# Attention heads gathered through DRAM, maxima split on GpSimd, and a rearranged expert stage

## What was changed

Each unit's heads go to DRAM in four DMAs, and each batch's come back in two: values on one 128-row tile, sums on another, both already in the layout that the projection needs (the rows of `wo` are reordered to match). VectorE takes reciprocals of the sums and GpSimd multiplies. The heads' and the batch's transposes on TensorE, and the division on VectorE, are gone. GpSimd splits the maxima, and their transpose stands one step later. The steps of projections, routing and sending are moved; scaling and sending are cut in smaller pieces. The pads after the experts' rows are written once before the last batch's rows, 640 rows each rather than 128. Results of blocks use eight buffers rather than four, their DRAM layout is contiguous for each partition, and they are loaded on two queues.

```diff
+        heads_dram = nc.dram_tensor("heads_dram", (NB, VR * H, T), F32, kind="Internal").ap()
...
+            def save_heads(u):
+                b, hg = divmod(u, NHG)
+                sp.wait_ge(heads_copied, u + 1)
+                by_head = heads_dram[b].rearrange("(r h) t -> h r t", h=H)
+                for a in range(HG):
+                    sp.dma_start(by_head[HG * hg + a], heads_sb[a * AUG:a * AUG + VR, u % 2, :]).then_inc(heads_saved[u % 2], 16)
+            def load_heads(b):
+                for k in range(2):
+                    sp.wait_ge(heads_saved[k], 16 * HG * NHG // 2 * (b + 1))
+                if b:
+                    sp.wait_ge(attn_ready, b)
+                for k in range(2):
+                    sp.dma_start(gathered[:, k, :], heads_dram[b, k * P:(k + 1) * P, :]).then_inc(gathered_loaded, 16)
+            def gather_heads(u):
+                save_heads(u)
+                if u % NHG == NHG - 1:
+                    load_heads(u // NHG)
             for u in range(NU):
                 load_shift(u)
+                if u >= 2:
+                    gather_heads(u - 2)
...
+            def pad(e):
+                sp.wait_ge(rows_counted, 1)
+                row = sp.value_load(free_row[0:1, e:e + 1], min_val=e * REGION, max_val=(e + 1) * REGION - PADS)
+                sp.dma_start(rows_dram[ds(row, PADS), :], c_pad).then_inc(pad_saved, 16)
...
+            for e in range(NE):
+                pad(e)
+            gather_heads(NU - 2)
             for n in range(4):
                 load_block(n)
+            gather_heads(NU - 1)
...
+            for b in (0, 2):
+                load_results(sp, b)
...
+            def apply_sums(b):
+                pool.wait_ge(inverted, b + 1)
...
+                nc.gpsimd.tensor_tensor(attnT[:], gathered[:, 0, :], gathered[:, 1, :], ALU.mult).then_inc(attn_ready, 1)
...
+                if m == QT * (NB - 1):
+                    pool.wait_ge(pad_saved, 16 * (NE + 1))
...
-            def normalise_heads(u):
+            def invert_sums(b):
+                dve.wait_ge(gathered_loaded, 16 * 2 * (b + 1))
+                nc.vector.reciprocal(gathered[:, 1, :], gathered[:, 1, :]).then_inc(inverted, 1)
...
-            def split_maxima(u):    # VectorE; the same four operations are now GpSimd's
...
-            def turn_heads(u):
-            def turn_attn(b):
             def out_project(b):
+                pe.wait_ge(attn_ready, b + 1)
...
+SHIFT_LATER = 1
-    at = [(4 * (u + 1), "shift", u) for u in range(NU)] + [(4 * (u + 3) + 2, "heads", u) for u in range(NU - 1)]
+    at = [(4 * (u + 1) + SHIFT_LATER, "shift", u) for u in range(NU)]
...
-    chain = ("attn", "out", "norm2", "turn", "logits", "gate exp", "choose", "scale", "ranks")
-    for b, when in ((0, (27, 29, 31, 33, 35, 36, 37, 38, 39)), (1, (43, 45, 47, 49, 50, 51, 52, 53, 54)),
-                    (2, (59, 60, 61, 63, 64, 65, 65, 66, 67))):
+    chain = ("attn", "out", "norm2", "turn", "logits", "gate exp", "choose", "pick", "scale", "scale others", "ranks")
+    for b, when, sent in ((0, (28, 29, 30, 33, 34, 35, 36, 37, 38, 38, 39), (40, 41, 42, 44)),
+                          (1, (44, 45, 46, 49, 50, 51, 52, 53, 54, 54, 55), (56, 57, 58, 60)),
+                          (2, (60, 61, 62, 63, 64, 64, 64, 65, 65, 65, 66), (66, 67, 67, 68))):
```

More of the change, by code:

```diff
@@ L51 @@
 EARLY = (2 * (NB - 1) * T - NE * (P - 1)) // P // 4 * 4
+PADS = T + P
 NBLK = (2 * NB * T + NE * (P - 1)) // P
@@ L54 @@
 LATE_ROOM = LATE + -LATE % 4
+YRING = 8
 ROW = E + 1
@@ L75, in weights @@
             [np.asarray(w_down).T, by_dimension(wk_up).reshape(L, 2 * E), np.asarray(wv_up)], 1)),
-        "l_wo": np.ascontiguousarray(np.asarray(wo)),
+        "l_wo": np.ascontiguousarray(np.asarray(wo).reshape(H, D, E).transpose(1, 0, 2).reshape(E, E)),
         "l_gate": np.ascontiguousarray(np.asarray(gate_w).T),
@@ L144, in build_block @@
         heads_sb = sb("heads_sb", [P, 2, T])
-        attn = sb("attn", [P, QT, E])
+        gathered = sb("gathered", [P, 2, T])
         attnT = sb("attnT", [P, T])
@@ L210, in build_block @@
         hidT = of_block_area(2, HP)
-        y_rows = of_block_area(4, E)
-        where = of_block_area(4, 1).bitcast(U32)
+        y_rows = of_block_area(YRING, E)
+        where = of_block_area(YRING, 1).bitcast(U32)
         ps_a = ps("ps_a", [P, 2, T])
@@ L257, in build_block @@
         hidT_ps, hidT_copied, down_done, y_ready = sem("hidT_ps"), sem("hidT_copied"), sem("down_done"), sem("y_ready")
-        y_sent = [sem(f"y_sent{k}") for k in range(4)]
+        y_sent = [sem(f"y_sent{k}") for k in range(YRING)]
         y_loaded = [sem(f"y_loaded{b}") for b in range(NB)]
@@ L276, in chain_parts, with load_results @@
             return parts[:, b % 2, 1 if c < 2 else c % 2]
+        y_tok = y_dram.rearrange("(k p t) e -> p k t e", k=2, t=NT)
+        def load_results(queue, b):
+            if b < 2:
+                for k in range(YRING):
+                    queue.wait_ge(y_sent[k], 16 * len(range(k, NBLK, YRING)))
+            queue.dma_start(y_sb[:, :, tiles(b), :], y_tok[:, :, tiles(b), :]).then_inc(y_loaded[b], 16)
         @block.sync
@@ L352, in _ @@
                         sp.dma_start(dst, src).then_inc(r_loaded, 16)
[L354 to L358, removed]
-            def load_block(n):
[L361 to L367, removed]
+            def pad(e):
+                sp.wait_ge(rows_counted, 1)
+                row = sp.value_load(free_row[0:1, e:e + 1], min_val=e * REGION, max_val=(e + 1) * REGION - PADS)
+                sp.dma_start(rows_dram[ds(row, PADS), :], c_pad).then_inc(pad_saved, 16)
+            def load_block(n):
+                if n in FIRST_OF_TABLE:
+                    i = FIRST_OF_TABLE.index(n)
+                    sp.wait_ge(table_ready, 2 * i + 1)
+                    sp.wait_ge(rows_sent, 16 * 2 * QT * (NB - 1 + i))
                 if n >= 4:
@@ L435, in take_part1, with split_maxima @@
                 nc.gpsimd.tensor_tensor(chain_parts(c)[:, 2], rest, chain_parts(c)[:, 1], ALU.subtract).then_inc(part2_done, 1)
[L437 to L440, removed]
+            def split_maxima(u):
+                own, done = negmax[:, u % 2], 4 * u
+                pool.wait_ge(max_read, NM * (u + 1))
+                if u:
+                    pool.wait_ge(bank_filled, filled("shift", u - 1))
+                nc.gpsimd.tensor_copy(shift[:, 0], own).then_inc(shift_step, 1)
+                pool.wait_ge(shift_step, done + 1)
+                nc.gpsimd.tensor_tensor(shift_rest[:], own, shift[:, 0], ALU.subtract).then_inc(shift_step, 1)
+                pool.wait_ge(shift_step, done + 2)
+                nc.gpsimd.tensor_copy(shift[:, 1], shift_rest[:]).then_inc(shift_step, 1)
+                pool.wait_ge(shift_step, done + 3)
+                nc.gpsimd.tensor_tensor(shift[:, 2], shift_rest[:], shift[:, 1], ALU.subtract).then_inc(shift_step, 1)
+                pool.wait_ge(shift_step, done + 4)
+            def apply_sums(b):
+                pool.wait_ge(inverted, b + 1)
+                if b:
+                    pool.wait_ge(bank_filled, filled("out", b - 1))
+                nc.gpsimd.tensor_tensor(attnT[:], gathered[:, 0, :], gathered[:, 1, :], ALU.mult).then_inc(attn_ready, 1)
             def second_deviation(b):
@@ L453, in second_norm, with send_rows @@
                                             ALU.subtract, ALU.mult).then_inc(xn2_ready, 1)
-            def send_rows(b):
+            def send_rows(m):
+                b, j = divmod(m, QT)
                 pool.wait_ge(place_ready, b + 1)
[L457 to L462, removed]
+                if m == QT * (NB - 1):
+                    pool.wait_ge(pad_saved, 16 * (NE + 1))
+                for k in range(2):
+                    pool.wait_ge(rows_ready, 2 * m + k + 1)
+                    nc.gpsimd.indirect_dma_start(
+                        out=rows_dram, out_offset=bass.IndirectOffsetOnAxis(ap=place[:, k, j:j + 1], axis=0),
+                        in_=rows[:, k, j, :], in_offset=None).then_inc(rows_sent, 16)
             deviation(0)
             deviation(1)
-            split(0)
+            add_products(0)
+            take_part0(0)
+            take_part1(0)
             v_rows = v_aug[:, :, 0:QT * H * VR].rearrange("p s (n r) -> p s n r", r=VR)
@@ L469, in _ @@
             nc.gpsimd.memset(v_aug[:, :, QT * H * VR:], 0.0).then_inc(aug_filled, 1)
[L470 to L480, removed]
+            add_products(1)
+            take_part0(1)
+            take_part1(1)
+            for what, n in STEPS:
+                if what == "stats":
+                    normalise(n)
+                elif what == "project" and n % 2:
+                    add_products(n // 2 - 2)
+                elif what == "round0":
+                    take_part0(n)
+                elif what == "round1":
+                    take_part1(n)
+                elif what == "split":
+                    split_maxima(n)
```

(144 more changed lines are left out.)

87 lines of the change are left out of this document (17 added, 70 removed).

## The program it belongs to

```python
q, k, v = (x @ wq), (x @ w_down @ wk_up), (x @ w_down @ wv_up)   # of the normalised x; q and k rotated
scores = where(page[k] <= page[q], q @ k.T / sqrt(8), min)
x = x + (softmax(scores) @ v).reshape(B, T, E) @ wo
s = softmax(norm(x) @ gate_w.T); sel = top_k(s + expert_bias, 2)
routed = norm(x)[token] * s[token, sel]                          # sorted by expert
x = x + sum over the two experts of (silu(routed @ w1[e]) * (routed @ w3[e])) @ w2[e]
```

## Where the time went without the edit

| what | before |
|---|---|
| time, median of 3 runs | 398.72 us (395.68 to 402.63) |
| profiled execution, its own time | 397.14 us |
| its span | 395.0 us |
| busy: TensorE, VectorE, ScalarE, GpSimd | 300.1, 234.4, 163.6, 116.0 us |
| TensorE, 90 to 130 us (attention) | 35.38 of 40 us, granted clock 0.99 |
| TensorE, 230 to 262 us (end of attention) | 26.89 of 32 us, granted clock 0.79 |
| TensorE, 320 to 360 us (expert blocks) | 40 of 40 us, granted clock 1.00 |
| TensorE, 380 to 395 us (results) | 0 of 15 us |

### One profiled run, no edit

One profiled execution on the slowest core, in us unless ns is written; L12 is line 12 of the kernel. 1 busy time (PEld: TensorE's weight loads), 2 busy tenths in 40 slices (PEclk: granted clock), 3 DMA queues, 4 the chain that ended last, 5 costly groups with the idle time before them and its releaser, 6 DMA issues.

```text
span 395.0 us, 6388 instructions
## 1 busy us (share of the span) xinstructions
PE 300.1 (76%) x1884; PEld 166.5 (42%) x1884; DVE 234.4 (59%) x705; ACT 163.6 (41%) x329; POOL 116.0 (29%) x124
## 2 busy tenths in 40 slices
PE   3764256978889896798858888869968699999920
PEld 1331022324435442344423343226845578778710
DVE  4549186678777888778786874613457133433405
ACT  1101000545447564465563655735652245444400
POOL 1413041135023410254002440430416444434420
PEclk9968556779999999899978996687997899999975
DMA  7024835321023113177000700011213322122028
GB/s 222 32 83 146 233 135 157 91 59 43 32 92 121 44 43 91 37 199 257 10 2 15 189 1 3 28 42 26 53 37 76 86 55 56 47 62 63 20 72 247
DMA packets 28888, 32.65 MB, mean 83 GB/s; under 512 B 4986, under 2 KB 26621, under 8 KB 28127
## 3 DMA queue, kind: packets, MB, share of 16 engines
q1 hardware_dynamic: 20936, 22.69, 20.1%
q10 hardware_dynamic: 5648, 5.34, 4.9%
q0 software_dynamic: 2272, 4.22, 3.3%
HBM read 23.64 MB, written 9.46 MB: 84 GB/s over the span
## 4 chain that ended last, share of the span: by engine, by line
PE 51%; DVE 20%; SPq 9%; DMA 9%; issue 6%; POOL 3%; ACT 1%; ACTq 1%; POOLq 0%; DVEq 0%
PE ps_b L1151 11%; DVE negmax L699 8%; PE ps_o L1063 7%; PE ps_a L1024 7%; PE ps_b L1047 6%; PE ps_a L1168 6%; SPq L304 4%; PE ps_a L1162 3%; DMA k_dram<-parts 2%; POOL rows_dram L460 2%; DMA stack<-shiftT 2%; PE ps_m L1071 2%; PE ps_m L992 2%; PE ps_b L988 2%; SPq L298 2%
## 5 line engine op out<-in xcount | busy, mean ns | idle before, releaser
L699 DVE TENSOR_REDUCE negmax<-ps_a 128x1 f32<-128x512 f32 (+3 forms) x176 | 108.3, 640 | 27.7 <-PE ps_a L1024 25.8
L540 ACT ACTIVATE work<-ps_b 128x1024 f32<-128x1024 f32 (+3 forms) x128 | 83.8, 703 | 85.7 <-PE ps_b L1047 85.0
L1024 PE MATMUL ps_a<-stack 96*128 96x512 bf16 (+3 forms) x256 | 69.9, 331 | 27.6 <-DVE negmax L699 24.3
L1047 PE MATMUL ps_b<-stack 99*128 99x512 bf16 (+3 forms) x256 | 61.5, 328 | 2.7 <-ACT work L540 1.9
L1151 PE MATMUL ps_b<-stack 128*128 x156 | 56.7, 488 | 1.1 <-ACT stack L594 0.7
L1024 PEld LDWEIGHTS ps_a<-stack 96*128 96x128 bf16 x256 | 22.3, 101 | 81.8 <-DVE negmax L699 63.7
L486 POOL DMA_INDIRECT y_dram<-stack x39 | 38.2, 980 | 54.6 <-DVE stack L915 45.0
L460 POOL DMA_INDIRECT rows_dram<-rows,place x32 | 31.2, 974 | 76.9 <-DVE place L810 68.1
L1063 PE MATMUL ps_o<-work,v_aug 128*32 128x128 f32 (+3 forms) x512 | 52.3, 484 | 0.0
L910 DVE TENSOR_TENSOR stack<-ps_b,stack 128x352 f32<-128x352 f32 x39 | 20.5, 525 | 26.9 <-ACT stack L600 26.6
L1168 PE MATMUL ps_a<-stack 128*128 (+1 forms) x234 | 33.9, 283 | 0.0
(11 more groups left out here) (147 smaller groups left out, 315.3 us busy)
## 6 DMA issues: line engine op xcount, KB each, us to landing
stack<-k_dram SPq DMA_DIRECT2D x27, 128.0 KB
stack<-q_dram SPq DMA_DIRECT2D x9, 384.0 KB
stack<-L_ffn_w ACTq DMA_DIRECT2D x2, 1408.0 KB, 15.8
stack<-rows_dram SPq DMA_DIRECT2D x39, 64.5 KB
stack<-y_dram SPq DMA_DIRECT2D x8, 256.0 KB, 4.8
k_dram<-parts SPq DMA_DIRECT2D x12, 128.0 KB, 1.8
q_dram<-parts SPq DMA_DIRECT2D x12, 128.0 KB, 1.8
stack<-c_qrows SPq DMA_DIRECT2D x3, 384.0 KB
```

The costliest lines, as they stand in the source:

```text
L540: nc.scalar.activation(prob[:, v % 2, 2 * j:2 * j + 2, 0:n], ps_b2[:, j, :, 0:n], ACT.Exp, scale=SCALE).then_inc(exp_done, 1)
L699: nc.vector.tensor_reduce(to[:, a:a + nh, qt], ps_a[:, m % 2, 0:nh * P * (qt + 1)].rearrange("p (a k) -> p a k", a=nh), AXX, ALU.max, nega ...
L1024: last = nc.tensor.matmul(ps_a[:, m % 2, a * keys:(a + 1) * keys], qs(b, h, qt * P, P, SHIFT_ROW), ks(b, h, 0, keys, SHIFT_ROW), start=Tru ...
L1047: last = nc.tensor.matmul(ps_b2[:, j, a, 0:T - kt * P], ks(b, h, kt * P, P, ROWS), qs(b, h, kt * P, T - kt * P, ROWS), start=True, stop=True)
```

## Timing with the edit

The kernel now needs 8.4% more time.

The changed kernel takes 430.7 us (median of four, 428.81 to 433.43) against 398.48 us before: a ratio of 1.084, 95% interval 1.074 to 1.094. It is slower by some 32 us. The profiled execution after has a span of 427.8 us.

The account below looks back on a forecast made before the run. The prediction took TensorE in attention to be held by its own work and two waits on VectorE. Its terms summed as 398.7 - 24 - 4 - 4 + 9 = 376 us, range 356 to 397.

Parts of the forecast that it names:

- Less work and fewer waits on TensorE in attention, minus 24 us: TensorE in attention: 11.2 us of head transposes and most of 17.0 us of maxima waits go; 24 of 28 us counted.
- The round trip, plus 9 us: Heads through DRAM, about 11 us per batch: TensorE's projection, one step behind, waits 3 us for each of three batches.
- The end, minus 4 us: At the kernel's end, four result loads on two queues replace eight on one, saving 4 us of issues.
- Earlier rows before the expert blocks, minus 4 us: Gap before the expert blocks: scattered rows that start a step sooner shorten it by 4 us.
- The way to a slower kernel: Before the first expert block: longer pads ahead of block loads plus a doubled round trip give 409 us; chance of slower 0.11.

## Looking back

### Why the prediction was wrong

It forecast 376 us and a faster kernel; the kernel took 430.7 us. The measured cause is two parts of the change, the way of the heads through DRAM and the later loads of queries and keys; each was put back alone, and both together:

| | keys of the later batches a unit later (as changed) | a unit earlier (as before) |
|---|---|---|
| heads through DRAM (as changed) | 430.7 us | 412.6 us |
| heads on TensorE (as before) | 407.5 us | 392.8 us |

The round trip of the heads costs 23.2 us, or 19.8 us where the keys come early. The later loads of keys (`LOAD_AFTER` 5, 6, 9, 10 rather than 4, 5, 8, 9) cost 18.1 us, or 14.7 us where the heads stay on TensorE. Together they cost 37.9 us (430.7 - 392.8), and all the rest of the change gives back 1.9% of the time before. The kernel before took 399.2 us beside the lower right time and 397.2 to 398.5 us beside the other three, so differences with that time are good to some 2 us. Where the time lies, up to the first expert matmul:

| | first expert matmul | TensorE busy | idle | granted clock |
|---|---|---|---|---|
| before | 267.4 us | 198.9 us | 68.5 us | 0.86 |
| as changed | 294.6 us | 198.9 us | 95.7 us | 0.79 |
| heads on TensorE | 279.3 us | 201.9 us | 77.4 us | 0.84 |
| keys a unit earlier | 277.1 us | 190.7 us | 86.4 us | 0.82 |
| both | 263.5 us | 192.9 us | 70.6 us | 0.88 |
| heads through DRAM; keys earlier, weights and chain later | 280.3 us | 202.2 us | 78.1 us | 0.80 |

- *Less work and fewer waits on TensorE in attention, minus 24 us.* The wait for the split maxima, 17.0 us, is gone as forecast, but a wait removed was counted as time saved, and that failed too. With the heads on TensorE and the keys early, the kernel still has the maxima split on GpSimd and their transpose later; it took only 6.4 us less than the kernel before beside it, and TensorE stood 70.6 us up to the first expert matmul, against 68.5 us. Other waits had taken the place of the one removed: for the first blocks' rows 7.1 us against 3.0 us, for queries 4.6 us against 1.8 us. What the heads' transposes alone were worth was not tried apart from the round trip.
- *The round trip, plus 9 us.* This is the first step that failed, by its size. Against the 11.2 us of transposes that it replaced, the round trip was to be worth some 2 us; it cost 23.2 us net. The prediction took 1.8 us for a write to land and 4.9 us for a load, read from a store of keys and a load of results, and so 2 us of standing for VectorE in each batch. In the second batch the last write took 7.42 us and the load 6.69 us, because the expert weights were moving at the same time; VectorE stood 9.3 us there and 14.5 us in all, and with the weights loaded later 3.6 us. What each such wait does was missed too: the maxima behind the reciprocal in VectorE's order of work wait as well, then the split, the store of the maxima and everything behind it on SyncE's queue. One unit took 22.9 us instead of some 11. The reciprocal itself was sized well: 3.35 us, against 3.1 us. But the landing is not all: with the keys early, the weights later and three or two more steps for the heads, VectorE no longer waited for them, and the kernel still took 413.1 us, some 20 us more than with the heads on TensorE. There TensorE's projections, one step behind the reciprocal, stood 2.5 to 4.1 us for it and the product in each of the four batches, of which the prediction counted three; about half of the 20 us is matmuls that took 9.3 us longer, 80 transposes fewer though they are, at a granted clock of 0.80 rather than 0.88, and why the clock fell there stays open. The expert stage, with the fourth batch's round trip in it, took 111.8 us from the first to the last matmul with w1 or w3, against 106.9 us with the heads on TensorE.
- *The moved steps had no term.* This is the second step that failed. The sum gave the moved loads of keys nothing. Before, the third batch's keys left at 118.7 us; after, at 136.7 us, behind the next unit's maxima and four writes of heads, and TensorE waited for them until 147.0 us. The wait in the records is 10.2 us in two places, yet moving the loads back gave 18.1 us: up to the first expert matmul 9.3 us less standing and 8.2 us less in the matmuls, whose granted clock rose from 0.79 to 0.82. After the second stall, from 212 to 230 us, it had been 0.73.
- *The end, minus 4 us.* From the last matmul with w1 or w3 to the end it is 20.9 us, against 21.1 us. Fewer issues did not help: the results now move as four loads of 512 KB at once, and the one that ended last took 7.64 us against 4.91 us before.
- *Earlier rows before the expert blocks, minus 4 us.* Not seen: TensorE waited 5.2 us for the first blocks' rows, against 3.0 us before. The scattered rows of the third batch took 5.50 us to land against 2.37 us before, while eight pads of 322.5 KB were under way. The pads' own price was not tried by itself; with the pads kept, the heads on TensorE and the keys early, the kernel was 1.9% faster than before, so they are not the loss.
- *The way to a slower kernel.* The prediction named pads ahead of the block loads and a round trip twice as long, 409 us, with a chance of 0.11. The round trip was the right suspect, but it held up the maxima and not only the first block, and the keys were missing from it.

### What to carry to other kernels

A transfer that takes work off one engine puts a wait on another: list every instruction that stands behind that wait in its engine's order of work, and every transfer behind it on its queue, before counting the saved work. A wait that a change removes is not yet time saved: here 17.0 us of waits went, and other waits took their place. Take the time of a transfer from a stretch with the traffic it will meet, not from the fastest row of the trace. And when a rearrangement moves loads that feed the busiest engine, compare their issue with their first use before anything else: here one line with four numbers was worth 18.1 us.

### What the runs showed of the hardware

- A write of 32 KB to DRAM took 1.7 us from issue to landing in the median of 64; on the chain, with 1.4 MB loads of weights from another engine's queue under way, the last of four took 7.42 us, and 2.10 us with those loads moved away.
- VectorE's reciprocal of 128x512 float32 takes 3348 ns, where a sum of the same shape takes 692 ns there and a product 1258 ns on GpSimd. The Trainium skill ("VectorE: DVE Perf Modes", First, the fixed hardware budget) describes the reciprocal as an iterative divide with a repeat count of 8. In this trace it took 4.8 times as long as the sum (3348/692).
- The granted clock, a mean between its two levels of 1.2 and 2.4 GHz as a share of the higher, was lower in most runs in which TensorE stood longer, but not in all. Up to the first expert matmul it was 0.79 with 95.7 us of standing, 0.82 with 86.4 us (keys early) and 0.88 with 70.6 us (heads on TensorE as well), yet 0.80 with 78.1 us (heads through DRAM, with keys early, weights and chain later). TensorE's busy time was 198.9 us after the change, with 80 transposes fewer than in the 198.9 us before.
